# A four-stage transformer kernel: experts gathered in pairs, a pipelined expert stage, value products two steps behind the scores, and causal zeroing on GpSimd

### What does this kernel compute?

```python
# 1 causal attention, 16 heads of 8
scores = einsum('bshi,bthi->bsth', q, k) + mask      # -inf above the diagonal
x = x + einsum('bsth,bthi->bshi', softmax(scores / sqrt(d)), v) @ Wo
# 2 mixture of experts: 64 experts, 8 of them for a token, at most 64 tokens for an expert
xb = x_buf[:E * C].reshape(E, C, -1)                 # gathered tokens
h = silu(einsum('ecd,edf->ecf', xb, w_gate)) * einsum('ecd,edf->ecf', xb, w_up)
y = einsum('ecf,efd->ecd', h, w_down)
x = x + segment_sum(y[slot] * weight, token) + shared_expert
# 3 linear attention, 16 heads of 64, features softmax(Kq) and softmax(-Kq)
kv = cumsum(kf * v); o = (qf @ kv) / (qf . cumsum(kf)); x = x + o @ Wo
# 4 low-rank feed-forward with gelu
x = x + gelu(x @ U1 @ V1 + b1) @ U2 @ V2 + b2
```

### What does the change do?

In attention `probs` gets a third buffer, the value product of a step is issued two steps later instead of one, the product with `mask_kq` is dropped, and GpSimd sets the probabilities above the diagonal to zero. In the expert stage two experts share one indirect DMA of 128 rows, two accumulators of double length replace four, and the groups run through three stages (transposition, hidden layer, output) one step apart instead of in rounds. In linear attention GpSimd adds the summed rows to `x` in place; `xc` and its copy are gone.

```diff
+                    for m in range(B * NG * len(GROUPS)):
+                        qh, kt = GROUPS[m % len(GROUPS)]
+                        if kt * P >= qh * HALF:
+                            pool.wait_ge(exp_done, m * HG + HG + 3)
+                            square = probs[:, m % (LAG + 1), :, 0:P]
+                            nc.gpsimd.affine_select(out=square, in_=square, compare_op=ALU.is_ge, fill=0.0, base=0,
+                                                    pattern=[[0, HG], [1, P]], channel_multiplier=-1).then_inc(zeroed, 1)
...
-                        if diag:
-                            last = nc.tensor.matmul(ps[:, 0:P], identB[:], mask_kq[:], start=False, stop=True)
-                        last.then_inc(s_full, 1)
...
-                        pe.wait_ge(exp_done, b * S_PER + (g * len(GROUPS) + n) * HG + HG + 3)
+                        if kt * P >= qh * HALF:
+                            pe.wait_ge(zeroed, zeros.step())
+                        else:
+                            pe.wait_ge(exp_done, b * S_PER + (g * len(GROUPS) + n) * HG + HG + 3)
...
-                                if n > 0:
-                                    weigh_group(b, g, n - 1)
+                                if n >= LAG:
+                                    weigh_group(b, g, n - LAG)
...
-                        for j in range(EG):
-                            e = n * EG + j
+                        for j in range(EG // 2):
+                            q = n * EG // 2 + j
                             nc.gpsimd.indirect_dma_start(
                                 out=xs[:, n % NB, j, :], out_offset=None, in_=x_rows,
-                                in_offset=bass.IndirectOffsetOnAxis(ap=slot_row[:, e:e + 1], axis=0),
+                                in_offset=bass.IndirectOffsetOnAxis(ap=slot_row[:, q:q + 1], axis=0),
...
                             if n > 0:
                                 pool.wait_ge(y_added[j], 16 * n)
                             nc.gpsimd.indirect_dma_start(
-                                out=y_sums[j], out_offset=bass.IndirectOffsetOnAxis(ap=slot_row[:, e:e + 1], axis=0),
-                                in_=ys[:, e, :], in_offset=None, bounds_check=T + CAP - 1, oob_is_err=True,
+                                out=y_sums[j], out_offset=bass.IndirectOffsetOnAxis(ap=sum_row[:, q:q + 1], axis=0),
+                                in_=ys[:, q, :], in_offset=None, bounds_check=2 * SIDE - 1, oob_is_err=True,
...
-                    for i in range(ROUNDS):
...
+                    for n in range(NX + 2):
+                        if n < NX:
+                            k = n % NB
...
-                        for k in range(NB):
-                            pe.wait_ge(m_free, M_.now() + 1 if k else M_.now() + 2)
+                        if 0 < n <= NX:
+                            k = (n - 1) % NB
+                            pe.wait_ge(m_free, base + moved_at(n - 1, 0) + 2)
...
-                        for k in range(NB):
+                        if n > 1:
+                            k = (n - 2) % NB
...
                         add_up(nc.gpsimd.tensor_tensor(rows[:, k, 0:2], rows[:, k, 0:2], rows[:, k, 2:4], ALU.add))
-                        nc.gpsimd.tensor_tensor(rows[:, k, 0], rows[:, k, 0], rows[:, k, 1], ALU.add).then_inc(combined, 1)
+                        add_up(nc.gpsimd.tensor_tensor(rows[:, k, 0], rows[:, k, 0], rows[:, k, 1], ALU.add))
+                        x = x_all[:, b * NT + t, :]
+                        add_up(nc.gpsimd.tensor_tensor(x, x, rows[:, k, 0], ALU.add))
+                        pool.sem_inc(rows_used, 1)
+                        pool.sem_inc(combined, 1)
...
-                        dep(nc.vector.tensor_tensor(xc[:], x_tile(b, t), rows[:, k, 0, :], ALU.add))
-                        dve.sem_inc(rows_used, 1)
-                        nc.vector.tensor_copy(x_tile(b, t), xc[:])
-                        dep(nc.vector.bn_stats(stat[:, k, :], xc[:]))
+                        dep(nc.vector.bn_stats(stat[:, k, :], x_tile(b, t)))
```

More of the change, by code:

```diff
@@ L61, in build @@
     VW = 32
+    LAG = 2
     q_parts = nc.dram_tensor("q_parts", (2 * SPLITS - 1, P, S), BF16, kind="Internal").ap()
     k_parts = nc.dram_tensor("k_parts", (SPLITS, P, S), BF16, kind="Internal").ap()
-    NACC = 4
+    NACC, SIDE = 2, T + CAP
     x_rows = nc.dram_tensor("x_rows", (T + CAP, D + E), F32, kind="Internal").ap()
-    y_sums = [nc.dram_tensor(f"y_sums{a}", (T + CAP, D), F32, kind="Internal").ap() for a in range(NACC)]
+    y_sums = [nc.dram_tensor(f"y_sums{a}", (2 * SIDE, D), F32, kind="Internal").ap() for a in range(NACC)]
     with ExitStack() as whole:
@@ L78, in build @@
         xn2T_all = sb("xn2T_all", [P, T])
-        slot_row = sb("slot_row", [CAP, E], I32)
+        slot_row = sb("slot_row", [P, E // 2], I32)
+        sum_row = sb("sum_row", [P, E // 2], I32)
         identF = sb("identF", [P, P])
@@ L112, in build @@
             mask_qk = sb("mask_qk", [P, P], BF16)
-            mask_kq = sb("mask_kq", [P, P], BF16)
             rank = sb("rank", [P, HALF])
-            spare = sb("spare", [CAP, 1])
+            spare = sb("spare", [P, 1])
             parts = sb("parts", [P, 2, SPLITS, S], BF16)
@@ L121, in build @@
             v_next = sb("v_next", [P, NT, D])
-            probs = sb("probs", [P, 2, HG, HALF])
+            probs = sb("probs", [P, LAG + 1, HG, HALF])
             row_max = sb("row_max", [P, HG * NT])
@@ L139, in build @@
             slot_key = sb("slot_key", [E, CAP])
-            empty = sb("empty", [CAP, E])
-            row_f = sb("row_f", [CAP, E])
+            empty = sb("empty", [P, E // 2])
+            row_f = sb("row_f", [P, E // 2])
             qp_out, kp_out = sem("qp_out"), sem("kp_out")
@@ L150, in build @@
             xe_ready, xe_out, zero_out = sem("xe_ready"), sem("xe_out"), sem("zero_out")
+            zeroed = sem("zeroed")
             keys_ready, keys_moved = sem("keys_ready"), sem("keys_moved")
@@ L172, in d_items @@
                 items = []
-                if n == 1 and (g > 0 or not first):
+                if n == LAG and (g > 0 or not first):
                     items.append(("out", b, g - 1, NH - 1) if g > 0 else ("out", b - 1, NG - 1, NH - 1))
-                if n == FILL - 4:
+                if n == FILL - 3:
                     items.append(("out", b, g, 0))
@@ L267, in batch @@
                             zero_sums(3)
-                            sp.wait_ge(zero_out, 16 * (1 + NACC * (B + 1)))
+                            sp.wait_ge(zero_out, 16 * (1 + 2 * NACC * (B + 1)))
                             sp.sem_inc(xe_free, 1)
@@ L315, in _ @@
                                             allow_small_or_imprecise_dtypes=True))
-                    done(nc.gpsimd.iota(spare[:], pattern=[[0, 1]], base=0, channel_multiplier=1,
-                                        allow_small_or_imprecise_dtypes=True))
+                        done(nc.gpsimd.iota(spare[m * CAP:(m + 1) * CAP, :], pattern=[[0, 1]], base=0, channel_multiplier=1,
+                                            allow_small_or_imprecise_dtypes=True))
                     done(nc.gpsimd.memset(first_keys[:], 0.0))
@@ L335, in d_give @@
                         ins.then_inc(d_full, 1)
-                    pe.sem_inc(pv_done, 2)
+                    pe.sem_inc(pv_done, LAG + 1)
                     pe_in = Tally()
@@ L402, in item @@
                             ps = d_take()
-                            d_give(nc.tensor.transpose(ps[0:CAP, 0:E], slot_key[:], identF[0:E, 0:E]))
+                            for m in range(2):
+                                last = nc.tensor.matmul(ps[m * CAP:(m + 1) * CAP, 0:E], slot_key[:], identF[0:E, 0:E], start=True, stop=True)
+                            d_give(last)
                         elif kind == "xT+":
@@ L479, in batch @@
                         if last:
-                            weigh_group(b, NG - 1, len(GROUPS) - 1)
+                            for n in range(len(GROUPS) - LAG, len(GROUPS)):
+                                weigh_group(b, NG - 1, n)
                             item("out", b, NG - 1, NH - 1)
@@ L676, in item @@
                             ps = d_get()
-                            dep(nc.vector.tensor_scalar(empty[:], ps[0:CAP, 0:E], 0.0, spare[:, 0:1], ALU.is_equal, ALU.mult))
-                            dep(nc.vector.scalar_tensor_tensor(row_f[:], ps[0:CAP, 0:E], -1.0, empty[:], ALU.mult, ALU.add))
-                            dep(nc.vector.tensor_scalar(slot_row[:], row_f[:], float(T), None, ALU.add))
+                            for m in range(2):
+                                part = slice(m * CAP, (m + 1) * CAP)
+                                key = ps[part, m:E:2]
+                                dep(nc.vector.tensor_scalar(empty[part], key, 0.0, spare[part, 0:1], ALU.is_equal, ALU.mult))
+                                dep(nc.vector.scalar_tensor_tensor(row_f[part], key, -1.0, empty[part], ALU.mult, ALU.add))
```

(114 more changed lines are left out.)

30 lines of the change are left out of this document (12 added, 18 removed).

### Where does the old version spend its time?

The page is one execution under the profiler, slowest core; times in us unless marked ns, Lnnn a source line. Parts: engine busy times, 40 slices in busy tenths (PEclk is TensorE's granted clock), DMA queues, the critical chain, the costliest instruction groups (busy, mean ns, idle before and its releaser), DMA issues. The chain is left out here.

```text
span 2412.6 us, 29277 instructions
## 1 busy us (share of the span) xinstructions
PE 1799.6 (75%) x11618; PEld 1177.0 (49%) x11618; DVE 1596.1 (66%) x2366; ACT 834.8 (35%) x1410; POOL 502.2 (21%) x281
## 2 busy tenths in 40 slices
PE   1788888988888874332235888888888888888778
PEld 1234333333333333332224777677776777777722
DVE  4667677566776635110047999999999999998432
ACT  0255543543454451000013444444444343343222
POOL 3000000000000002555522333323333333332100
PEclk9699887877797786555557999999999999999977
DMA  3416002100210002323110000000000000000000
GB/s 90 99 36 166 21 14 75 22 21 15 77 36 14 1 1 68 58 60 59 15 59 11 10 10 10 10 10 10 10 10 10 6 9 10 10 5 1 4 17 17
DMA packets 92611, 71.44 MB, mean 30 GB/s; under 512 B 27425, under 2 KB 84642, under 8 KB 90178
## 3 DMA queue, kind: packets, MB, share of 16 engines
q1 hardware_dynamic: 85314, 64.40, 10.3%
q0 software_dynamic: 7168, 5.25, 1.7%
HBM read 45.17 MB, written 24.30 MB: 29 GB/s over the span
## 5 line engine op out<-in xcount | busy, mean ns | idle before, releaser
L514 ACT ACTIVATE probs<-psS 128x512 f32<-128x512 f32 (+3 forms) x768 | 351.3, 492 | 416.4 <-PE psS L433 255.6
L554 DVE TENSOR_REDUCE row_max<-psD 128x1 f32<-128x128 f32 (+7 forms) x512 | 370.9, 754 | 184.9 <-PE psD L351 179.2
L1032 POOL TENSOR_TENSOR feat<-feat,den 128x2048 f32<-128x2048 f32 x64 | 231.8, 3622 | 683.6 <-DVE den L1321 683.6
L350 PE MATMUL psD<-k_stack,q_stack 72*128 72x512 bf16 (+3 forms) x768 | 251.1, 386 | 76.8 <-DVE row_max L554 50.1
L430 PE MATMUL psS<-q_stack,k_stack 73*128 73x512 bf16 (+3 forms) x768 | 272.4, 371 | 9.2 <-ACT probs L514 6.6
L781 POOL DMA_INDIRECT xs<-x_rows,slot_row x64 | 62.6, 978 | 932.6 <-PEq L822 913.4
L1162 PE MATMUL psD<-v,atT 128*128 128x128 f32 x1024 | 197.0, 285 | 49.5 <-DVEq L1313 46.7
L445 PE MATMUL psO<-probs,v_aug 128*32 128x512 f32 (+3 forms) x1536 | 195.8, 587 | 0.0
L1162 PEld LDWEIGHTS psD<-v,atT 128*128 128x128 f32 x1024 | 157.9, 198 | 70.0 <-DVEq L1313 52.4
L1165 PE MATMUL psD<-state,qfT 128*128 128x128 f32 x896 | 173.2, 275 | 0.0
L1213 ACT ACTIVATE feat<-feat 128x2048 f32<-128x2048 f32 x64 | 122.5, 1913 | 145.8 <-DVEq L1314 145.5
(11 more groups left out here) (194 smaller groups left out, 3038.0 us busy)
## 6 DMA issues: line engine op xcount, KB each, us to landing
q_stack<-q_parts SPq DMA_DIRECT2D x48, 192.0 KB
k_stack<-k_parts SPq DMA_DIRECT2D x48, 192.0 KB
y_sums<-xe SPq DMA_DIRECT2D x16, 512.0 KB, 5.4
rows<-y_sums SPq DMA_DIRECT2D x128, 64.0 KB, 1.9
q_parts<-parts SPq DMA_DIRECT2D x4, 768.0 KB, 3.7
k_parts<-parts SPq DMA_DIRECT2D x4, 768.0 KB, 3.5
x_rows<-xe SPq DMA_DIRECT2D x4, 768.0 KB, 3.8
wg<-in_L_ffn_w_gate SPq DMA_DIRECT2D x16, 192.0 KB, 3.9
```

The lines of the kernel that those rows point to most:

```text
L350: nc.tensor.matmul(ps[:, k0:k1], q, k_stack[0:KROWS, hd, k0:k1], start=True, stop=k1 < w)
L514: nc.scalar.activation(probs[:, n % 2, j, 0:w], psS[:, (S_.pos - 1) % 3, 0:w], ACT.Exp, scale=SCALE).then_inc(exp_done, 1)
L554: d_done(nc.vector.reduce_max(row_max[:, i:i + 1], ps[:, 0:(qt + 1) * P], AX))
L1032: nc.gpsimd.tensor_tensor(f, f, den[:, t % 2, s].unsqueeze(2).broadcast_to([P, 2 * H1, FD]), ALU.mult).then_inc(scaled, 1)
```

### What were the times without the change?

| what | us |
|---|---|
| time, median of three (lowest to highest) | 2413.55 (2406.62 to 2415.23) |
| the profiled execution's own time | 2415.07 |
| its span in the trace | 2412.6 |
| PE / DVE / ACT / POOL busy in the span | 1799.6 / 1596.1 / 834.8 / 502.2 |

### What did the forecast say?

Three stages, each with its own limit: linear attention by VectorE, experts by GpSimd's issues, attention by mask products on TensorE. Gains of 90, 72 and 35 us sum to about 197 us, so 2,216 us; 8 in 10 between 2,140 and 2,300.

### Faster or slower?

The edit saved 5.5% of the run time.

| what | before | after |
|---|---|---|
| median, us (lowest to highest) | 2413.7 (2406.62 to 2415.23) | 2282.68 (2263.22 to 2285.22) |
| ratio, 95% interval | | 0.9445 (0.9389 to 0.9501) |
| profiled execution / its span | 2415.07 / 2412.6 | 2285.22 / 2283.5 |

The kernel became 131 us faster.

What follows compares the result with a forecast made beforehand.

Steps and rivals of the forecast that it cites:

- the experts: Expert stage: half as many indirect DMA issues with twice the rows save 72 us, or nothing if cost goes by rows.
- linear attention: Linear attention: taking the addition and copy, 121 us, off VectorE's path gains 90 us, capped at 133 us by TensorE's slack.
- attention: Attention: dropping 512 mask products, 31 to 61 us of TensorE time, was counted as a gain of 35 us.
- a quarter more for an indirect DMA of twice the rows: Expert stage: estimated cost of a double issue, bringing four experts from 12.1 to 7.5 us.
- 12.1 us for four experts: Expert stage: time of GpSimd's back-to-back gathers (1.31 us) and additions (1.71 us) before the change, counted sixteen times.
- stood behind GpSimd's multiplication: Linear attention: VectorE's addition into xc, 3,557 ns, is so long because it waits for GpSimd's multiplication of feat, 3,622 ns.
- the freed time would shorten the tile: Linear attention: VectorE holds the tile, so removing 32 x 3.78 = 121 us from its path was expected to gain 90 us.
- the time of the dropped products would be saved at an unchanged clock: Attention: each dropped mask product saves TensorE 0.06 us, 0.12 at half clock; 35 us counted.
- a loss of clock as a way to end slower: Attention: a less busy TensorE loses clock; one of three causes named together for ending near 2,440 us; slower 0.03.
- GpSimd's zeroing hides behind the products: Attention: GpSimd's zeroing is hidden by the two steps of delay, while waits for VectorE's maxima stay; 35 us counted.

### Why the prediction came out in total and missed in its terms

The forecast was 197 us of gain, 2,216 us; 131 us were measured, 2,283 us. No term had the right size: the experts gave 57 us more than forecast, linear attention 54 less and attention 62 less, and the feed-forward layer, which was not in the sum, cost 6. That the total came as near as it did is luck, as the misses offset one another.

**The main cause of the measured gain is the expert stage, 129 us where 72 were forecast.** The price of an issue was near, and too high: I had guessed a quarter more for an indirect DMA of twice the rows, and in the stage's means it is 9% for a gather (1,068 against 978 ns) and 12% for an addition (1,583 against 1,417 ns). What failed is the base: I took 12.1 us for four experts from a slice in which GpSimd issued without a gap, multiplied it by sixteen, and put the step from rounds to a pipeline at nothing. Outside that slice, at the start of each round of sixteen experts, GpSimd waited 17 to 22 us for the first result, 73 us in all. With 64 rows to an issue again but the three-step pipeline kept, the stage took 218 us, against 276 before and 148 after: 58 us come from the pipeline, 71 from the pairs on top of it. The forecast named only the second, and its 72 us came true by two misses: at the measured price of 6.5 us for four experts (two gathers, two additions and 0.30 us between issues) the pairs would have given about 90 us, an estimate, but the faster GpSimd waits about 2 us for VectorE's results in six more places, and 22.9 us instead of 13.9 for the first one.

**Linear attention gave 36 us where 90 were forecast.** That VectorE's addition of 128 columns took 3,557 ns because it stood behind GpSimd's multiplication of 3,622 ns was right: in one tile the multiplication ran from 1706.48 to 1710.10 us and the addition from 1706.69 to 1710.25, and the same addition takes 486 ns on GpSimd, and 3,254 ns when it is put back on VectorE. The Trainium skill, "SBUF — State Buffer", section "SBUF: two separate sides", says that a VectorE operation with two inputs in SBUF and a GpSimd operation that reads SBUF exclude each other on the shared port for the whole instruction; the trace agrees, by these times. The step that failed is that the freed time would shorten the tile. The next thing on VectorE needed TensorE's products of queries and keys, which were not ready: its idle time there rose from 7.7 to 91 us in 850 us of the stage. In one tile VectorE went from the start of the reduction into `den` to its next product, with the mask `upper`, in 7.34 us before and 6.01 us after: 1.3 us gained of the 3.8 us that the addition and its copy had taken. The wait had mostly covered another wait. With only the addition and its copy back on VectorE the stage took 33 us more.

**Attention cost 27 us where a gain of 35 was forecast** (14 to 27 us over three traces with the same attention products). The step that failed is that the time of the dropped products would be saved at an unchanged clock. The work did shrink: counting each microsecond at the lower clock as half, an estimate, the stretch held 787 - 255 / 2 = 659 us before and 814 - 437 / 2 = 595 us after. But 182 us more lay at the lower clock, which by the same estimate cost 91 us. I had named a loss of clock as a way to end slower, with a less busy TensorE as the reason, and the runs do not bear that reason out: with the mask products put back the clock was 0.71 and attention took 855 us, with the zeroing kept as well 0.78 and 810 us, and neither came back to the 0.84 of before. What the runs show in its place is where part of the loss can be won back. In the changed kernel TensorE waits 1.38 us for VectorE's copy of a group's sums before it transposes them, and nine of the ten waits of this length stand at the head of 24 to 35 us at the lower clock. With that transposition one step later, and no work changed, the waits were 0.9 us instead of 25, the low clock 320 us instead of 437, the stretch 766 us instead of 814, and the kernel took 0.925 (0.9177 to 0.9321) of the time before instead of 0.9445 (0.9389 to 0.9501). But the wait alone does not explain the loss: the kernel before waited for the same copy as often and longer, 33.7 us in all and up to 3.15 us at once, and where the clock fell there it was back after 6 to 17 us; and with both the mask products and the zeroing in the kernel, the clock stayed up behind four waits of 1.32 to 1.33 us. Why the low clock outlasts the wait by so much more after the change stays open. So does the rest: 320 us are still more than 255, and whether the second step of delay costs clock by itself was not settled (with one step 0.9357, its interval overlapping the changed kernel's, and 375 us in the trace). That GpSimd's zeroing hides behind the products was right, and would be with one step of delay too.

### What carries over to other kernels?

Read a stage's time from its first to its last instruction before multiplying a busy slice: the waits between rounds can be worth as much as the rounds' own pace. When an operation only waits for another engine, look what its successor waits for; only the distance between the two ends can be gained. And where one engine's copy stands right before another engine's use of it, follow the granted clock behind that wait, as more than the wait can be lost: here 48 us came back with 24 us of waits.

### What did the hardware show that I had not expected?

At the lower clock TensorE could be busy 10.00 of 10 us, with score and value products, and not be granted the upper one for some 30 us, while in the kernel before no stay at the lower clock lasted longer than 21 us, also behind waits of up to 3.15 us. An indirect DMA's cost on GpSimd goes mostly by the issue: in the mean 1.07 against 0.98 us for 128 against 64 gathered rows.
